# Sliding-window attention with 16 first keys: first keys copied beside each sub-block's keys, four heads sharing one transpose and one output bank

### What is the reference?

```python
xn = layernorm(x)                       # x: 16 x 2048 x 2048
q  = (xn @ Wq).reshape(B, S, 16, 128)   # 16 heads of 128
kv = xn @ Wkv                           # 2048 -> 512
k, v = heads(kv @ Wk), heads(kv @ Wv)
mask = (ki <= qi) & ((qi - ki < 128) | (ki < 16))
attn = softmax(where(mask, q @ k.T / sqrt(128), min))
x + (attn @ v) @ Wo + ffn(xn)           # ffn: gate, 2048 -> 8192 -> 2048
```

### What does the change do?

- A sub-block's keys are followed by the batch's 16 first keys in the same tile (`kbuf`, 144 columns a sub-block). GpSimd writes these copies (`first_keys`). A score tile is keys of the sub-block before, first keys, own keys: 272 columns, by one matmul, or two where the ring wraps.
- The probabilities of four heads lie in one tile. VectorE copies their first-key columns, 16 a head, into a tile of 4 x 32 columns (`gather_first`), and TensorE transposes that once for four heads.
- The four heads' results lie side by side in one bank. The first values of a batch lie in `vper` at four partition offsets, one for each head of a group, and the four products with them follow the fourth head's. ScalarE empties the bank once for four heads, with 512 columns.

```diff
@@ -43,13 +46,14 @@
 
 
 def _build_masks():
-    m = np.full((3, 128, 272), NEGBIG, dtype=np.float32)
+
+    m = np.full((3, 128, KW), NEGBIG, dtype=np.float32)
     r = np.arange(128)[:, None]
-    j = np.arange(256)[None, :]
-    m[0, :, :256][(j >= 128) & (j <= 128 + r)] = 0.0
-    m[1, :, :256][(j <= 15) | ((j >= r + 1) & (j <= r + 128))] = 0.0
-    m[2, :, :256][(j >= r + 1) & (j <= r + 128)] = 0.0
-    m[2, :, 256:] = 0.0
+    j = np.arange(128)[None, :]
+    m[:, :, KC:][:, j <= r] = 0.0
+    m[1, :, :128][(j < PER) | (j > r)] = 0.0
+    m[2, :, :128][j > r] = 0.0
+    m[2, :, 128:KC] = 0.0
     return m.astype(BF)
 
 
...
@@ -393,7 +399,15 @@
 
     def columns(it):
         back, first = window(it)
-        return slice(0 if back else 128, 272 if first else 256)
+        return slice(0 if back else KC, KW)
+
+    def spread(m):
+
+        return NS * (m + 1) + m // BPB + 1
+
+    def firsts(it):
+
+        return len([i for i in range(GH - 1, it + 1, GH) if window(i)[1]])
 
     def tensor_program(e):
         def chunk(n, c):
...
@@ -533,8 +547,8 @@
             if it % NIT == 0:
                 wait_evicted(e, ("q", m, 15))
                 wait_evicted(e, ("k", m, 15))
-            if it % (NIT * BPB) == 0:
-                e.wait_ge(v_per, 2 * (m // BPB) + 1)
+            if it % NIT == 0:
+                e.wait_ge(g_k, spread(m))
             if it >= 2:
                 e.wait_ge(a_exp, it - 1)
             else:
@@ -543,20 +557,20 @@
             q = qT[m % 2][:, h, s * 128:(s + 1) * 128]
             a, b = slot_k(m * NS + s + KS - 1), slot_k(m * NS + s)
             ps = ps_s[b2]
+            keys = kbuf[:, h, :, :].rearrange("p s n -> p (s n)")
             if back and a < b:
-                i = e.matmul(ps[:, 0:256].rearrange("p (s n) -> p s n", n=128), q,
-                             kbuf[:, a:b + 1, h, :], start=True, stop=True)
+                i = e.matmul(ps[:, 0:KW], q, keys[:, a * KC:a * KC + KW],
+                             start=True, stop=True)
             else:
                 if back:
-                    e.matmul(ps[:, 0:128], q, kbuf[:, a, h, :], start=True, stop=True)
-                i = e.matmul(ps[:, 128:256], q, kbuf[:, b, h, :], start=True, stop=True)
-            if first:
-                i = e.matmul(ps[:, 256:272], q, kper[m // BPB][:, h, :],
+                    e.matmul(ps[:, 0:KC], q, keys[:, a * KC:(a + 1) * KC],
+                             start=True, stop=True)
+                i = e.matmul(ps[:, KC:KW], q, keys[:, b * KC:b * KC + 128],
                              start=True, stop=True)
             i.then_inc(t_sc, 1)
 
         def transpose_p(it):
-            b4 = it % 4
+            p, j = p_sb[it // GH % 2], it % GH
             e.wait_ge(v_p, it + 1)
             if it >= 1:
                 e.wait_ge(a_pT, it)
@@ -564,9 +578,13 @@
                 wait_ffn_evicted(e, 6)
             back, first = window(it)
             pT = as_bf(ps_p)
-            for c in [0] * back + [1] + [2] * first:
-                i = e.transpose(pT[:, c * 128:(c + 1) * 128],
-                                p_sb[b4][:, c * 128:(c + 1) * 128], id_bf[:])
+            if back:
+                e.transpose(pT[:, 0:128], p[:, j, 0:128], id_bf[:])
+            i = e.transpose(pT[:, 128:256], p[:, j, KC:KW], id_bf[:])
+            if first and j == GH - 1:
+                e.wait_ge(v_fst, firsts(it))
+                i = e.transpose(pT[:, 256:384],
+                                p_fst[it // GH % 2][:].rearrange("p j n -> p (j n)"), id_bf[:])
             i.then_inc(t_pT, 1)
 
         def attend(it):
@@ -574,21 +592,30 @@
             if it % NIT == 0:
                 wait_evicted(e, ("v", m, 3, NS - 1))
             if it % (NIT * BPB) == 0:
-                e.wait_ge(v_per, 2 * (m // BPB) + 2)
+                e.wait_ge(v_per, GH * (m // BPB + 1))
             e.wait_ge(a_pT, it + 1)
-            if it >= 1:
-                e.wait_ge(a_av, it)
-            else:
-                wait_ffn_evicted(e, 7)
+            j = it % GH
+            if j == 0:
+                if it >= GH:
+                    e.wait_ge(a_av, it // GH)
+                else:
+                    wait_ffn_evicted(e, 7)
             back, first = window(it)
             p = pT_sb[it % 2]
             hs = slice(h * 128, (h + 1) * 128)
-            keys = [vbuf[:, slot_k(m * NS + s + KS - 1), hs], vbuf[:, slot_k(m * NS + s), hs],
-                    vper[m // BPB][:, hs]]
-            seen = [0] * back + [1] + [2] * first
-            for c in seen:
-                i = e.matmul(ps_o[:, 0:128], keys[c], p[:, c * 128:(c + 1) * 128],
-                             start=(c == seen[0]), stop=(c == seen[-1]))
+            out = ps_o[:, j * 128:(j + 1) * 128]
+
+
+            if back:
+                e.matmul(out, vbuf[:, slot_k(m * NS + s + KS - 1), hs], p[:, 0:128],
+                         start=(j == 0), stop=False)
+            i = e.matmul(out, vbuf[:, slot_k(m * NS + s), hs], p[:, 128:256],
+                         start=(j == 0 and not back), stop=(j == GH - 1 and not first))
+            if first and j == GH - 1:
+                for k in range(GH):
+                    hs = slice((h - j + k) * 128, (h - j + k + 1) * 128)
+                    i = e.matmul(ps_o[:, k * 128:(k + 1) * 128], vper[m // BPB][:, hs],
+                                 p[:, 256:384], start=False, stop=(k == GH - 1))
             i.then_inc(t_av, 1)
 
         def first_products(half, sub, r):
...
@@ -804,12 +831,15 @@
             i.then_inc(v_d, 1)
 
         def persist(b):
-            sk = slot_k(b * BPB * NS)
-            wait_evicted(e, ("k", b * BPB, 15))
-            e.tensor_copy(kper[b][:], kbuf[:, sk, :, 0:PER]).then_inc(v_per, 1)
+
+            src = vbuf[0:PER, slot_k(b * BPB * NS), :].rearrange("p (g j n) -> p g j n",
+                                                                 j=GH, n=128)
             wait_evicted(e, ("v", b * BPB, 3, NS - 1))
             e.wait_ge(g_zero, 2)
-            e.tensor_copy(vper[b][0:PER, :], vbuf[0:PER, sk, :]).then_inc(v_per, 1)
+            for j in range(GH):
+                dst = vper[b][32 * j:32 * j + PER, :].rearrange("p (g j n) -> p g j n",
+                                                                j=GH, n=128)
+                e.tensor_copy(dst[:, :, j, :], src[:, :, j, :]).then_inc(v_per, 1)
 
         def mask(it):
             m, s = it // NIT, it % NIT // H
@@ -830,10 +860,19 @@
             e.reciprocal(rinv[it % 4][:], rsum[it % 4][:]).then_inc(v_inv, 1)
 
         def normalize(it):
-            b4 = it % 4
             e.wait_ge(v_inv, it + 1)
-            p = p_sb[b4][:, columns(it)]
-            e.tensor_scalar(p, p, rinv[b4][:], None, ALU.mult).then_inc(v_p, 1)
+            p = p_sb[it // GH % 2][:, it % GH, columns(it)]
+            e.tensor_scalar(p, p, rinv[it % 4][:], None, ALU.mult).then_inc(v_p, 1)
+
+        def gather_first(it):
+
+            e.wait_ge(v_p, it + 1)
+            if firsts(it) == 1:
+                e.wait_ge(v_set, 4)
+            if firsts(it) > 2:
+                e.wait_ge(t_pT, (it // GH - 1) * GH)
+            e.tensor_copy(p_fst[it // GH % 2][:, :, 0:PER],
+                          p_sb[it // GH % 2][:, :, 128:KC]).then_inc(v_fst, 1)
 
         e.wait_ge(d_mask, 48)
         before = []
@@ -853,6 +892,8 @@
                 normalize(it - 1)
             if p >= 0 and 0 <= it < N_IT:
                 row_max(it)
+            if p >= 0 and 0 <= it - 1 < N_IT and it % GH == 0 and window(it - 1)[1]:
+                gather_first(it - 1)
 
     def scalar_program(e):
         for u in range(4):
...
@@ -1000,21 +1039,22 @@
             if it >= 2:
                 e.wait_ge(t_av, it - 1)
             back, first = window(it)
-            cols = slice(0 if back else 128, 384 if first else 256)
+            cols = slice(0 if back else 128, 384 if first and it % GH == GH - 1 else 256)
             e.copy(pT_sb[it % 2][:, cols], as_bf(ps_p)[:, cols]).then_inc(a_pT, 1)
 
         def copy_out(it):
+
             m, s, h = it // NIT, it % NIT // H, it % H
             e.wait_ge(t_av, it + 1)
-            e.copy(qT[m % 2][:, h, s * 128:(s + 1) * 128],
-                   ps_o[:, 0:128]).then_inc(a_av, 1)
+            e.copy(qT[m % 2][:, h - GH + 1:h + 1, s * 128:(s + 1) * 128],
+                   ps_o[:].rearrange("p (j n) -> p j n", n=128)).then_inc(a_av, 1)
 
         before = []
         for p, l in P.slots:
             it = p * NIT + l
             if p >= 0 and 0 <= it - 2 < N_IT:
                 copy_pT(it - 2)
-            if p >= 0 and 0 <= it - 3 < N_IT:
+            if p >= 0 and 0 <= it - 3 < N_IT and (it - 3) % GH == GH - 1:
                 copy_out(it - 3)
             for g in before:
                 if P.evac[g][0] == "A":
...
@@ -1196,12 +1236,27 @@
                         .rearrange("(s p) n -> p s n", p=128),
                         in_=base[n % RB][:]).then_inc(st_y[n % RB], 16)
 
+        def first_keys(m):
```

(54 more changed lines are left out.)

### Where does the old version spend its time?

The page is one execution under the profiler, slowest core; times in us unless marked ns, Lnnn a source line. Parts: engine busy times, 40 slices in busy tenths (PEclk is TensorE's granted clock), DMA queues, the critical chain, the costliest instruction groups (busy, mean ns, idle before and its releaser), DMA issues.

```text
span 5156.8 us, 76751 instructions; the slowest of 8 cores (5128.8 to 5156.8 us)
## 1 busy us (share of the span) xinstructions
PE 5062.2 (98%) x27095; PEld 2438.5 (47%) x27095; DVE 1474.9 (29%) x3550; ACT 1066.4 (21%) x2801; POOL 252.8 (5%) x369
## 2 busy tenths in 40 slices
PE   7999999999999999999999999999999999999998
PEld 4444444444444444444444444444455555455554
DVE  3201022230102223010232201011165555555554
ACT  3010100001010110101011010100054444444454
POOL 1101111000000000000000000000000000000001
PEclk9999999999999999999999999999999999999999
DMA  9777778833342473444246222223746657646647
GB/s 221 158 163 143 168 159 195 250 86 103 88 112 86 142 230 82 102 100 101 86 156 204 77 71 82 77 71 123 225 124 198 178 157 209 199 139 200 187 140 225
DMA packets 255916, 749.82 MB, mean 145 GB/s; under 512 B 20480, under 2 KB 109120, under 8 KB 248384
## 3 DMA queue, kind: packets, MB, share of 16 engines
q1 hardware_dynamic: 131872, 484.84, 28.8%
q0 software_dynamic: 117984, 216.04, 20.9%
q10 hardware_dynamic: 5696, 44.04, 2.6%
HBM read 684.03 MB, written 174.06 MB: 166 GB/s over the span
## 4 chain that ended last, share of the span: by engine, by line
PE 93%; DMA 4%; issue 1%; DVE 1%; ACT 1%; SPq 0%; ACTq 0%; POOL 0%; DVEq 0%; POOLq 0%
PE ps L466 33%; PE ps L480 33%; PE ps L500 11%; PE ps L525 8%; PE ps L508 2%; PE ps L515 2%; PE ps L568 2%; DMA ring<-w 1%; PE ps L590 1%; DMA ring<-wt 1%; PE ps L547 1%; DMA xln<-x 1%; DMA acc<-x 1%; PE ps L438 0%; PE ps L609 0%
## 5 line engine op out<-in xcount | busy, mean ns | idle before, releaser
L480 PE MATMUL ps<-ring,hT 128*128 128x512 bf16 x8192 | 1775.0, 379 | 1.9 <-DMA ring<-w 1.9
L466 PE MATMUL ps<-xnT,ring 128*128 128x512 bf16 x8064 | 1757.1, 381 | 12.2 <-DMA ring<-wt 8.4
L480 PEld LDWEIGHTS ps<-ring,hT 128*128 128x128 bf16 x8192 | 800.4, 98 | 963.3 <-issue 2.9
L466 PEld LDWEIGHTS ps<-xnT,ring 128*128 128x128 bf16 x8064 | 791.3, 98 | 973.2 <-issue 30.7
L739 DVE SCALAR_TENSOR_TENSOR acc<-ps,gcol,acc 128x512 f32<-128x512 f32 x512 | 384.1, 750 | 2640.2 <-PE ps L480 2636.9
L896 ACT ACTIVATE hT<-ps,b1T 128x512 bf16<-128x512 f32 x512 | 351.4, 688 | 3108.5 <-PE ps L466 3102.1
L500 PE MATMUL ps<-xnT,ring 128*128 128x512 bf16 x2560 | 591.2, 380 | 4.5 <-DMA ring<-wt 4.4
L525 PE MATMUL ps<-ring,qT 128*128 128x512 bf16 x2048 | 472.5, 379 | 0.1
L500 PEld LDWEIGHTS ps<-xnT,ring 128*128 128x128 bf16 x2560 | 241.7, 98 | 256.9 <-issue 8.0
L1004 ACT COPY pT_sb<-ps 128x384 bf16<-128x384 bf16 (+2 forms) x512 | 235.0, 459 | 397.8 <-PE ps L568 346.6
L994 ACT ACTIVATE p_sb<-ps,negmax 128x272 bf16<-128x272 f32 (+2 forms) x512 | 248.3, 485 | 302.3 <-DVE negmax L825 300.6
(11 more groups left out here) (79 smaller groups left out, 1908.2 us busy)
## 6 DMA issues: line engine op xcount, KB each, us to landing
ring<-wt SPq DMA_DIRECT2D x752, 512.0 KB, 6.4
ring<-w POOLq DMA_DIRECT2D x128, 512.0 KB, 13.1
wt<-ring SPq DMA_DIRECT2D x128, 512.0 KB, 6.7
acc_d<-acc POOLq DMA_DIRECT2D x16, 2048.0 KB, 16.1
base<-acc_d POOLq DMA_DIRECT2D x64, 512.0 KB, 12.0
y<-base POOLq DMA_DIRECT2D x64, 512.0 KB, 9.8
xln<-x ACTq DMA_DIRECT2D x24, 1024.0 KB, 9.5
acc<-x POOLq DMA_DIRECT2D x12, 2048.0 KB, 22.4
```

What stands on the lines that cost most here:

```text
L466: i = e.matmul(bank(g)[:], w[:, cc, jj * 128:(jj + 1) * 128], xnT2[:, half, c, :], start=(c == 0), stop=(c == 15))
L480: i = e.matmul(bank(g)[:], hT[:, c, s * 128:(s + 1) * 128], w[:, cc, :], start=(c == 0), stop=(c == 15))
```

### How fast was the old version?

| what | value |
| --- | --- |
| measured time, three runs | 5151.68, 5732.21, 5818.54 us |
| profiled execution's own time | 5158.39 us |
| its span (slowest core) | 5156.8 us |
| PE / PE weight load busy | 5062.2 us (98%) / 2438.5 us (47%) |
| DVE / ACT / POOL busy | 1474.9 us (29%) / 1066.4 us (21%) / 252.8 us (5%) |
| chain that ended last, share of PE | 93% |
| PE busy, sum of 3900 to 5156 us of the span | 1215.96 of 1256 us |
| PE / DVE / ACT busy, 4600 to 4700 us | 99.60 / 57.60 / 44.57 us of 100 |
| PE / DVE / ACT busy, 5000 to 5100 us | 89.05 / 62.80 / 57.08 us of 100 |

### Did it help?

Run time stayed within half a per cent, down by 0.41%.

| | before | after |
| --- | --- | --- |
| measured times, lowest of 8 | 5147.66 us | 5129.41 us |
| ratio, after to before | | 0.9959 (95%: 0.9941 to 0.9977) |
| attention stage, mean of cores 4 to 7 | 1496.3 us | 1472.3 us |
| of it, TensorE waiting for weight tiles | 0.1 us | 2.4 us |
| of it, TensorE waiting for ScalarE to empty the k products | 11.3 us | 7.0 us |

In some executions the cores of one die run with a lower granted clock and take longer (in the profiled execution after the change cores 0 to 3, at 0.94 where cores 4 to 7 have 0.996), so the ratio leaves those executions out, and stage times are read on the other die: cores 4 to 7, and for the kernel with ScalarE's work put back cores 0 to 3.

A forecast was written before the change was run, and what follows sets the result against it. The prediction took TensorE to bound the kernel, in the attention stage too. From 5155 us, less 29 us of TensorE's time, plus 6 us of new waits, it forecast about 5132 us, range 5108 to 5158.

The forecast's parts named there:

- The transposes: In TensorE's queue, three of four first-key transposes go: 336 at 0.057 us, 19 us less.
- The separate score matmuls: In TensorE's queue, 448 16-column matmuls go: 13 us less, minus 3 us for 16 more columns in the large one.
- ScalarE's relief: ScalarE has 272 ns less for three of four heads' results; TensorE doesn't wait for it, so next to nothing gained.
- The gather: In the last period every fourth transpose also waits for a gather behind the next maximum, 439 ns; taken as 6 us.
- The strongest way to a slower kernel: GpSimd's four copies aren't done at each block's start; 8 TensorE waits of 10 us would make it 5212 us.

### Why was the prediction right?

The forecast was 5132 us, 20 to 26 us less than before, and the runs that the ratio rests on gave 5129 to 5133 us. The main cause is the one it named: TensorE bounds the attention stage (the time from the first matmul with the attention's weights to the issue of the last store), and the change takes instructions out of its queue. Putting back only the 336 transposes, with ScalarE's and VectorE's work as changed, lengthened the stage by 13.1 us, and putting back only the 448 separate score matmuls by 6.3 us; the whole change had shortened it by 24.0 us (1496.3 to 1472.3 us). Putting ScalarE's work back, and some more (701.7 us busy from 3660 to 5100 us, where the kernel before had 678.8 us), lengthened it by 4.3 us once waits for weight tiles are left out. All waits of TensorE that the profile lists in the stage add up to 36.8 us before and 34.6 us after. So the gain is for the most part TensorE's queue time. But the terms of the sum were not all of the right size. Their net gain of 23 us is close to the measured one because their errors cancel, and that part of the agreement is luck.

- The transposes were priced at 19 us: 336 at 0.057 us. They are worth 14.5 us without the waits for weight tiles (the pieces of the projections' weights that DMA brings in), and about 16 us when the end of the stage, which varies by 1.7 us, is left out. The price of one is right: with them put back, the periods with full dense work grew by 2.4 to 2.7 us for 48 transposes. In the first and the last period they cost 0.4 and 1.5 us where their price makes 1.3 and 2.7 us. An instruction taken out there leaves TensorE waiting for VectorE's and ScalarE's chain instead. The transposes, each with a weight load of its own, start 0.055 us apart at a granted clock of 1.00. The Trainium skill ("TensorE: Matmul & The Clock Gate", section "Wait — 56ns, not 53.3ns?") gives 55.8 ns from start to start for 128 columns at 2.4 GHz, and the trace agrees. The 81 ns that the same page of the Trainium skill has for a stream with weight loads (section "Back-to-back issue gap") is not what this trace shows, and the measured distance decides.
- The separate score matmuls were priced at 10 us and are worth 5.7 us, for a like reason: 1.1 us in a period of 64 such iterations, where 1.3 us was expected, and 0.2 us in the first period, where 32 of them make 0.7 us and TensorE waits.
- ScalarE's relief was put at next to nothing, because ScalarE "isn't what TensorE waits for". The four heads' shared bank alone, in the kernel before, shortened the stage by 5.5 us. Of that, 4.0 us are TensorE's waits for ScalarE to empty a bank of k products (the matmuls that make the next block's keys), which fell from 11.3 to 7.3 us; those waits stood in the trace of before, and the forecast left them out. The last period, without k products, became 1.6 us shorter from its first to its last row maximum; why is open.
- The gather was put at 6 us of new waiting in the last period. It costs nothing that the trace shows: TensorE waits for normalized probabilities 17 times there before and after, 15.4 and 14.6 us in all, and no wait for the gathered tile is among its waits; the copy takes 0.19 us. No run left the gather out, so a small cost of it is not ruled out.
- The strongest way to a slower kernel, GpSimd's copies late at every block's start, did not come about: a copy takes 0.40 us, and TensorE starts the first block's scores without a wait where it had waited 1.3 us before. That gain is lost again two slots later, with 1.6 us of waiting for the first exponential: VectorE's first mask starts 2.6 us after the first scores, where it was 0.4 us, behind four copies of the first values in place of one. This wait was in no term.
- One more small loss was in no term: TensorE waits for weight tiles 2.4 us on the mean of cores 4 to 7, against 0.1 us before. It was 0.1 to 3.0 us in the experiments, and what sets it was not tried.

The last period shows how freed queue time becomes a wait. Timeline of PE, core 5, two slots without dense work between them; before:

```profile
5089.85 0.22 PE L590 MATMUL ps<-pT_sb,vper 128*128 128x128 bf16 x1
5090.11 0.27 PE L547 MATMUL ps<-kbuf,qT 128*128 128x256 bf16 x1
5090.22 0.17 PE L554 MATMUL ps<-kper,qT 128*128 128x16 bf16 x1
5091.06 0.33 PE L568 MATMUL ps<-id_bf_sb,p_sb 128*128 128x128 bf16 x3 [0.67 <-DVE p_sb L836]
```

After:

```profile
5064.44 0.22 PE L612 MATMUL ps<-pT_sb,vbuf 128*128 128x128 bf16 x1
5064.90 0.28 PE L562 MATMUL ps<-kbuf,qT 128*128 128x272 bf16 x1 [0.24 <-ACT p_sb L1033]
5065.85 0.22 PE L582 MATMUL ps<-id_bf_sb,p_sb 128*128 128x128 bf16 x1 [0.67 <-DVE p_sb L865]
```

From one slot's scores to the transposes it is 0.95 us in both, though the 16-column matmul between them is gone: the transposes wait for the normalized probabilities. And the scores themselves now wait 0.24 us for the exponential two iterations before, which they didn't.

### What carries over to other kernels?

Price an instruction that leaves the bounding engine's queue by the distance of the starts, not by its busy time (0.056 us and not 0.22 us for a transpose here), and count it in full only in the stretches where that engine doesn't wait: of 336 transposes at that price, 19 us, the stage gave 14.5 us. And read every short wait of the bounding engine before calling another engine's relief worthless: 24 waits for ScalarE of at most 0.7 us each made 11.3 us, and a third of that time went with one wide copy, and one hand-over of the bank, in place of four.

### What did the runs show of the hardware?

A matmul over 16 columns holds TensorE for 0.03 us (from 4604.58 to 4604.61 us in the timeline of before), about half of what one over 128 columns takes (0.055 us), though it has an eighth of the columns. The Trainium skill ("TensorE: Matmul & The Clock Gate", section "Wait — 56ns, not 53.3ns?") says that starts never come closer than about 25 ns however few the columns are, and these rows agree. Four copies of 128 x 128 by ScalarE from a bank took 4 x 272 = 1088 ns, one of 128 x 512 took 589 ns: the 512-column copy takes little more than two narrow ones.
